# Outputs next to the following transposed scores, masks behind them, and VectorE's second-tile work later, in a two-layer conditioned attention kernel

## The chip, the cores and the metric

One NeuronCore of a Trainium2 chip runs the kernel. The metric is the device time of one execution in microseconds (us). An execution is one launch of the whole program: two transformer layers over four batch rows, all weights and inputs read from HBM, the result written back.

## The reference

The input `x` is (4, 256, 256): four rows of 256 tokens with 256 channels, with a condition vector of 256 per row.

```python
# layer 0, per row: adaptive norm, 16 query heads on 4 key heads of 16, a fixed sparse mask
h = (x - mu) * rsqrt(var + 1e-5) * (1 + scale) + shift      # scale, shift = t_emb @ W_ada.T + b_ada
q = h @ Wq.T;  c_kv = h @ Wkd.T;  k = c_kv @ Wku.T;  v = c_kv @ Wvu.T
q, k = rope(q), rope(k)
scores = q . k / sqrt(16), -inf where outside_window and not global, or in a future block of 128
x = x + (softmax(scores) @ v) @ Wo.T
# layer 1: adaptive norm, 16 heads with normed q and k, an additive mask (all zeros in these inputs), an MLP
a = ln(x) * (scale1 + 1) + shift1
q, k, v = a @ Wqkv.T + bias;  qn = q / |q| * exp(min(sml, log 100));  kn = k / |k|
x = x + (softmax(qn . kn + bias) @ v @ Wproj.T + bproj) * gamma1
x = x + (gelu_tanh((ln(x) * (scale2 + 1) + shift2) @ Wfc1.T + bfc1) @ Wfc2.T + bfc2) * gamma2
```

## The kernel before

The order of the work on each engine is written out by hand; the engines meet through semaphores that count. No engine looks ahead: it runs its own list from top to bottom and stands at each `wait_ge` until the count is there.

**Units.** Attention is cut into eight units `k` of 0 to 7: units 0 to 3 are the four rows in layer 0, units 4 to 7 the four rows in layer 1. In the code `n = k + 1`, `nn = k + 2`, `p = k - 1`, and `layer(k)` is `k // 4`. A unit has four groups `g` of four heads. The four heads of a group lie in four slots of 32 partitions. For each group TensorE does these steps, spread over the lists of the unit so that other work stands between them:

- `scores(k, g)` (products at L1044, masks at L1026): queries against keys, four heads in four PSUM banks. Only their row maxima are used: VectorE's `maxima` (L725) writes them, negated, into `stack` as one more query feature.
- `shifted_queries(k, g)` (L1057): two transposes of the stacked queries with their maxima. ScalarE copies them to `q2` (`take_shifted`, L501).
- `scores_T(k, g)` (products at L1078, masks at L1068): keys against these queries, so the scores come transposed and with the maximum subtracted. ScalarE's `exps` (L507) turns them into `prob`, two heads at a time (`a` is 0 or 1).
- `outputs(k, g)` (L1096): values, with a column of ones, against `prob`. ScalarE copies the result (`take_outputs`, L512).
- `transposed_outputs(k, g)` (L1103): two transposes of it, from which VectorE's `divide` (L732, L737) makes `o`.

Of the shapes, both scores use 32 rows by 128 columns of the array at a time, outputs 128 rows by 32 columns, and everything else the whole array.

**Masks.** In layer 0 the fixed mask `hide` is brought into the bank by a product with the identity, in bf16, before the products of the scores are added to it: 324 columns a bank for scores, 384 for transposed scores. In layer 1 the mask is an input. VectorE and TensorE count its entries that aren't zero, TensorE reads the flag after unit 2 (`plain_flag`) and takes a branch without masks if there are none, as with these inputs.

**Banks.** PSUM has eight banks. Six form three pairs, given out in turn by `pair_order` (L73); a use waits until the use three places before it has been consumed (`take_pair`, L913): scores by `maxima`, transposed scores by `exps`. One bank (`OB`) holds the outputs, the transposed queries and the transposed outputs. One bank (`XB`) is shared by normed rows, projections, fills and gathered outputs, in the order of `xb_order` (L48): each of its uses waits until ScalarE has taken the one before. In that order `norm nn` stands directly ahead of `fill n 0`.

**Fills.** `fill(n, f)` (L1001) transposes a part of the stacked queries and keys of the next unit, and ScalarE copies them to `qk` and `qr` (`take_fill`, L490, L491, L496). A layer 1 unit has four fills of four transposes; its last, `fill(k, 3)`, lies within the unit itself. A layer 0 unit has three. `fill(n, 0)` also needs all stacked heads of unit `n`.

**Preparing heads.** For a layer 0 unit VectorE's `rope_stack(n, t)` (L681 to L691) turns the heads of token tile `t` (two tiles of 128 tokens) in five operations: two products with the sine and cosine tables and sums into `stack`. `prepare(n, t)` calls it, or `head_squares` for layer 1. GpSimd meanwhile adds biases, makes values and splits the MLP weights into high and low parts (`split_w`, L378, L380), in units 0 to 3.

**Order around the change.** In TensorE's unit: transposed scores of group 0, scores of group 2, outputs of group 0, `fill(k, 3)` in layer 1, transposed scores of group 1, the projection of the unit before, the transposed norm (L971) of `nn`, shifted queries of group 2, scores of group 3, outputs of group 1, `fill(n, 0)`, transposed outputs of group 1, transposed scores of group 2, a projection of `nn` (L995), and so on to group 3. On ScalarE `take_norm(nn)` (L465, two operations) stands behind `take_shifted(k, 2)`. On VectorE a unit ends with the maxima of unit `n`'s group 1, `prepare(nn, 1)` and the division of group 3.

Of the kernel before, what the change touches and what calls it, by code (L numbers as in the profile page):

```python
# [5 lines left out]
P = 128  # L6
# [123 lines left out]
def build(nc, x, condT, w_adaT, w_ada1T, b_adaT, b_ada1, wqT, wkd, wkuvT, woT, wqkvT, q_bias, v_bias,  # L130
# [6 lines left out]
    with ctx:  # L137
# [308 lines left out]
        def _(act):  # L446
# [71 lines left out]
            def unit(k):  # L518
# [8 lines left out]
                take_outputs(k, 0)  # L527
                if layer(k) == 1:
                    take_fill(k, 3)

                exps(k, 1, 0)
# [3 lines left out]
                take_outputs(k, 1)  # L535
                if n < UNITS:
                    take_fill(n, 0)

# [57 lines left out]
        def _(dve):  # L596
# [191 lines left out]
            def unit(k):  # L788
                n, nn, p = k + 1, k + 2, k - 1
                maxima(k, 2, 0)  # L790
                maxima(k, 2, 1)
                if n < UNITS and layer(n) == 1:
                    head_norms_newton()
                    head_norms_scale()
# [35 lines left out]
                prepare(nn, 1)  # L830
# [62 lines left out]
        def _(pe):  # L893
# [126 lines left out]
            def open_scores(k, g, masked):  # L1020

                first = [take_pair("s", k, g, a) for a in range(2)]
                banks = [first[j // 2] + j % 2 for j in range(GROUP)]
                if layer(k) == 0:
                    for bank in banks:
                        mm(ps[:, bank, 0:NT * SPAN], ident_b[:], hide[:, 0, 0:NT * SPAN], start=True, stop=False)  # L1026
                elif masked:
                    for bank in banks:
                        for a, part in enumerate((bias_hi, bias_lo)):
                            mm(ps[:, bank, :], ident_r[:], part[:, 0].rearrange("p t k -> p (t k)"), start=a == 0, stop=False)  # L1030
                return banks
# [29 lines left out]
            def scores_T(k, g, masked):  # L1061
# [4 lines left out]
                if L == 0:  # L1066
                    for bank in banks:
                        mm(ps[:, bank, 0:3 * P], ident_b[:], hide[:, 1, :], start=True, stop=False)  # L1068
                elif masked:
                    for bank in banks:  # L1070
                        for a, part in enumerate((bias_hi, bias_lo)):
                            mm(ps[:, bank, :], ident_r[:], part[:, 1].rearrange("p t q -> p (t q)"), start=a == 0, stop=False)
                opened = L == 0 or masked
# [267 lines left out]
```

## Time and profile before

| | |
|---|---|
| median of 3 runs | 271.96 us (270.91 to 273.3) |
| the profiled execution | 272.12 us |
| its span, first to last instruction | 269.8 us |
| TensorE busy | 254.3 us (94%), 2456 products |
| VectorE busy | 184.8 us (69%) |
| ScalarE busy | 142.5 us (53%) |
| GpSimd busy | 79.2 us (29%) |
| granted TensorE clock, mean | 0.987 |
| chain that ended last | TensorE 81%, VectorE 11%, issue 4%, ScalarE 3% |

The span begins with some 20 us of loads and set-up. Units 0 to 3 run from about 25 to 125 us, units 4 to 7 to about 220 us, and the MLP of the four rows fills the rest. Rows of a list in order of time read: start, duration (merged over the count at the end of the row), engine, line, operation, what it writes and reads, shape; in brackets the idle time before it and what released it. A product's end is modelled, so durations of TensorE's rows overlap: the distance between two starts is what a block takes. A row of busy time by stretch reads: the stretch, its length, then for each engine its busy time and number of instructions, the granted TensorE clock as a share of full, and the share and rate of the DMA engines.

### The profile page before, as it was taken

How to read it: one execution, taken by the hardware profiler on the slowest of the kernel's cores; microseconds unless marked ns; L12 is line 12 of the kernel's file. 1: busy time of each engine (PE TensorE's matmuls, PEld its weight loads, DVE VectorE, ACT ScalarE, POOL GpSimd, SP SyncE). 2: the span in 40 equal slices, each digit the busy share in tenths (PEclk: the TensorE clock that was granted, in tenths of full speed). 3: DMA queues.
4: the chain of work that ended last, by engine and by line, in shares of the span. 5: the costliest groups of instructions: out<-in, count | busy, mean ns of one | idle time of the engine just before them, and what ended most of it. 6: DMA issues, size and time to landing. Idle time of an engine off the chain costs nothing.

```text
span 269.8 us, 6177 instructions
## 1 busy us (share of the span) xinstructions
PE 254.3 (94%) x2456; PEld 176.8 (66%) x2456; DVE 184.8 (69%) x511; ACT 142.5 (53%) x260; POOL 79.2 (29%) x130
## 2 busy tenths in 40 slices
PE   8988899999979999999999999999879899999995
PEld 2745466576646656765665565567456588999995
DVE  2378455866892555756887888799965757977482
ACT  2143455446434544555777777777777475235150
POOL 3320940491978122312424230341300211200000
PEclk9799999999997999999999999999999999999999
DMA  6994043005000000000000000000000000101011
GB/s 194 350 324 107 0 186 131 1 2 158 1 0 2 1 2 2 0 2 0 2 0 2 4 0 1 2 2 0 2 0 4 0 2 0 41 0 41 0 39 46
DMA packets 8205, 11.16 MB, mean 41 GB/s; under 512 B 1512, under 2 KB 7024, under 8 KB 8048
## 3 DMA queue, kind: packets, MB, share of 16 engines
q1 hardware_dynamic: 7472, 10.67, 12.1%
q8 instruction: 22, 0.36, 0.6%
q10 hardware_dynamic: 704, 0.08, 0.2%
q14 instruction: 7, 0.06, 0.1%
HBM read 9.69 MB, written 1.06 MB: 40 GB/s over the span
## 4 chain that ended last, share of the span: by engine, by line
PE 81%; DVE 11%; issue 4%; ACT 3%; POOL 0%; DVEq 0%
PE ps L995 12%; PE ps L1078 10%; PE ps L1096 9%; PE ps L1216 9%; PE ps L1202 7%; PE ps L1044 6%; PE ps L1126 5%; PE ps L1001 5%; DVE stack L725 5%; PE ps L1103 4%; PE ps L1068 4%; PE ps L1057 3%; PE ps L1026 3%; PE ps L971 2%; PE ps L1113 2%
## 5 line engine op out<-in xcount | busy, mean ns | idle before, releaser
L725 DVE TENSOR_REDUCE stack<-ps 128x2 f32<-128x324 f32 (+1 forms) x128 | 67.5, 586 | 29.4 <-PE ps L1044 29.3
L507 ACT ACTIVATE prob<-ps 128x768 f32<-128x768 f32 (+1 forms) x64 | 55.2, 914 | 28.3 <-PE ps L1078 28.3
L1078 PE MATMUL ps<-q,qk 32*128 32x256 f32 (+1 forms) x512 | 33.3, 374 | 0.1
L1096 PE MATMUL ps<-prob,vaug 128*32 128x256 f32 (+1 forms) x512 | 31.5, 364 | 1.4 <-issue 0.5
L1078 PEld LDWEIGHTS ps<-q,qk 32*128 32x128 f32 x512 | 23.2, 184 | 10.3 <-issue 9.5
L341 POOL TENSOR_SCALAR var_eps<-mv 128x2 f32<-128x2 f32 x12 | 2.6, 221 | 91.8 <-DVE mv L661 91.8
L564 ACT ACTIVATE prob<-ps,bfc_sb 128x256 f32<-128x256 f32 x32 | 14.5, 477 | 23.9 <-PE ps L1202 23.6
L995 PE MATMUL ps<-wqkv_sb,hT 128*128 128x512 f32 (+1 forms) x64 | 23.0, 492 | 0.0
L1096 PEld LDWEIGHTS ps<-prob,vaug 128*32 128x32 f32 x512 | 13.9, 110 | 13.0 <-issue 6.0
L501 ACT ACTIVATE q<-ps 128x256 f32<-128x256 f32 x32 | 12.2, 382 | 16.6 <-PE ps L1057 16.4
L512 ACT ACTIVATE oT_raw<-ps 128x256 f32<-128x256 f32 x32 | 12.3, 383 | 13.0 <-PE ps L1096 13.0
L1202 PE MATMUL ps<-h_hi,w_lo 128*128 128x256 f32 x64 | 18.7, 292 | 0.0
L1216 PE MATMUL ps<-w_hi,g_lo 128*128 128x256 f32 x64 | 18.5, 289 | 0.0
L1216 PE MATMUL ps<-w_hi,g_hi 128*128 128x256 f32 x64 | 18.1, 283 | 0.0
L1202 PE MATMUL ps<-h_hi,w_hi 128*128 128x256 f32 x64 | 18.1, 283 | 0.0
L1216 PE MATMUL ps<-w_lo,g_hi 128*128 128x256 f32 x64 | 18.1, 283 | 0.0
L1202 PE MATMUL ps<-h_lo,w_hi 128*128 128x256 f32 x64 | 18.1, 283 | 0.0
L732 DVE RECIPROCAL den<-ps 128x8 f32<-128x8 f32 x32 | 6.5, 203 | 16.7 <-PE ps L1103 16.5
L1001 PE MATMUL ps<-ident,stack 128*128 128x128 f32 x104 | 17.4, 287 | 0.2
L1001 PEld LDWEIGHTS ps<-ident,stack 128*128 128x128 f32 x104 | 11.0, 141 | 6.9 <-issue 3.4
L1057 PE MATMUL ps<-ident,stack 128*128 128x128 f32 x64 | 13.0, 286 | 2.7 <-DVE o L737 2.5
L465 ACT ACTIVATE hT<-ps,adaT 128x256 f32<-128x256 f32 x24 | 12.2, 561 | 5.3 <-DVE adaT L612 5.3
(123 smaller groups left out, 511.3 us busy)
## 6 DMA issues: line engine op xcount, KB each, us to landing
w_ada_sb<-in_w_ada1T SPq DMA_DIRECT2D x1, 1536.0 KB, 8.9
w_ada_sb<-in_wfc1T SPq DMA_DIRECT2D x1, 1024.0 KB, 5.7
gamma<-gamma_dram SPq DMA_DIRECT2D x1, 1024.0 KB, 7.3
w_ada_sb<-in_wfc2T SPq DMA_DIRECT2D x1, 1024.0 KB, 5.6
wqkv_sb<-in_wqkvT SPq DMA_DIRECT2D x2, 384.0 KB, 9.2
out<-xs SPq DMA_DIRECT2D x3, 256.0 KB, 2.1
xs<-in_x SPq DMA_DIRECT2D x2, 256.0 KB, 3.7
w_ada_sb<-in_w_adaT SPq DMA_DIRECT2D x1, 512.0 KB, 4.2
```

Of the source, the lines that this page charges most:

```text
L507: nc.scalar.activation(prob[:, g % 2, 2 * a:2 * a + 2, 0:cols], ps[:, bank:bank + 2, 0:cols], ACT.Exp, scale=scale).then_inc(exp_done, 1)
L564: nc.scalar.activation(gT[:, f, :], ps[:, bank, col:col + T], ACT.Gelu_apprx_tanh, bias=bfc1_sb[:, f:f + 1]).then_inc(gelu_done, 1)
L725: nc.vector.tensor_reduce(stack[:, k % 2, :, GROUP * g + 2 * a + j, D], ps[:, bank_of(*use) + j, 0:cols].rearrange("p (t k) -> p t k", t=N ...
L995: last = mm(ps[:, bank, col:col + n1 - n0], hT[:, c, t * P:(t + 1) * P], w[:, c, n0:n1], start=c == 0, stop=c == NC - 1)
L1001: last = tr(ps[:, bank, at * T + t * P:at * T + (t + 1) * P], stack[:, n % 2, t, first:first + GROUP, :].rearrange("p h s -> p (h s)"), id ...
L1044: last = mm(ps[:, bank, col:col + k1 - k0], queries[slot(j), t * P:(t + 1) * P], keys_of[slot(j), k0:k1], start=not opened, stop=not opene ...
L1057: last = tr(ps[:, OB, T + t * P:T + (t + 1) * P], stack[:, k % 2, t, GROUP * g:GROUP * (g + 1), :].rearrange("p h s -> p (h s)"), ident[:])
L1078: last = mm(ps[:, bank, col:col + T - q0], qk[slot(j), key_at(k, g), kt * P:(kt + 1) * P], q2[slot(j), g % 2, q0:T], start=not opened, sto ...
L1096: last = mm(ps[slot(j), OB, q0:T], vaug[L][:, k % 2, kt, j if L == 0 else GROUP * g + j, :], prob[:, g % 2, j, kt * T:kt * T + T - q0], st ...
L1126: last = mm(ps[:, bank, t * C:(t + 1) * C], oT[:, c, t * P:(t + 1) * P], w[:, c, :], start=c == 0, stop=c == NC - 1)
L1202: last = mm(ps[:, bank, col:col + T], w[:, c, f * P:(f + 1) * P], h[:, i % 2, c, :], start=c == 0 and w is w1_lo, stop=c == NC - 1 and h i ...
L1216: last = mm(ps[:, FC2_BANK + t, 0:C], g[:, f, t * P:(t + 1) * P], w[:, f, :], start=f == 0 and g is g_lo, stop=f == NF - 1 and w is w2_lo)
```

## The change

On TensorE, in every unit: the transposed scores of group 1 stand directly behind the outputs of group 0, and `fill(k, 3)` of layer 1 behind both. `fill(n, 0)` goes ahead of the outputs of group 1, and the transposed scores of group 2 directly behind these outputs, with the transposed outputs of group 1 after them. In the transposed scores the masks come behind the products instead of ahead of them. In the scores of layer 0 the two pairs of banks are taken one after the other, each followed by its own masks, instead of both first. ScalarE's list follows TensorE's order: the first exponentials of group 1 ahead of `take_fill(k, 3)`, `take_fill(n, 0)` ahead of the outputs of group 1. On VectorE the second-tile heads of units 2 and 3 (layer 0) are turned behind the first two maxima of the unit before theirs instead of ahead of the last division of the unit before that.

```diff
 # ScalarE, unit(k)
                 take_outputs(k, 0)
+
+                exps(k, 1, 0)
                 if layer(k) == 1:
                     take_fill(k, 3)
-
-                exps(k, 1, 0)
                 exps(k, 1, 1)
                 take_shifted(k, 2)
                 take_norm(nn)
-                take_outputs(k, 1)
                 if n < UNITS:
                     take_fill(n, 0)
+                take_outputs(k, 1)
 # VectorE, unit(k)
                 maxima(k, 2, 0)
                 maxima(k, 2, 1)
+                if k > 0 and layer(n) == 0:
+                    prepare(n, 1)
...
                     maxima(n, 1, 0)
                     maxima(n, 1, 1)
-                prepare(nn, 1)
+                if nn < UNITS and layer(nn) == 1:
+                    prepare(nn, 1)
                 if n < UNITS:
                     divide(k, 3)
 # TensorE, open_scores(k, g, masked)
-                first = [take_pair("s", k, g, a) for a in range(2)]
-                banks = [first[j // 2] + j % 2 for j in range(GROUP)]
-                if layer(k) == 0:
-                    for bank in banks:
-                        mm(ps[:, bank, 0:NT * SPAN], ident_b[:], hide[:, 0, 0:NT * SPAN], start=True, stop=False)
+                banks = []
+                for a in range(2):
+                    first = take_pair("s", k, g, a)
+                    for bank in (first, first + 1):
+                        if layer(k) == 0:
+                            mm(ps[:, bank, 0:NT * SPAN], ident_b[:], hide[:, 0, 0:NT * SPAN], start=True, stop=False)
...
+                        banks.append(bank)
 # TensorE, scores_T(k, g, masked)
-                if L == 0:
-                    for bank in banks:
-                        mm(ps[:, bank, 0:3 * P], ident_b[:], hide[:, 1, :], start=True, stop=False)
...
                         last = mm(ps[:, bank, col:col + T - q0], qk[slot(j), key_at(k, g), kt * P:(kt + 1) * P],
-                                  q2[slot(j), g % 2, q0:T], start=not opened, stop=not opened or kt == NT - 1)
-                        if kt == NT - 1 and j % 2 == 1:
+                                  q2[slot(j), g % 2, q0:T], start=kt == 0, stop=kt == NT - 1 and not closed)
+                        if kt == NT - 1 and j % 2 == 1 and not closed:
+                            last.then_inc(st_written, 1)
+
+                if L == 0:
+                    for j, bank in enumerate(banks):
+                        last = mm(ps[:, bank, 0:3 * P], ident_b[:], hide[:, 1, :], start=False, stop=True)
+                        if j % 2 == 1:
                             last.then_inc(st_written, 1)
 # TensorE, unit(k, masked)
                 outputs(k, 0)
+
+                scores_T(k, 1, masked)
                 if layer(k) == 1:
                     fill(k, 3)
-
-                scores_T(k, 1, masked)
                 transposed_outputs(k, 0)
...
                 scores(k, 3, masked)
-                outputs(k, 1)
                 if n < UNITS:
                     fill(n, 0)
-
+                outputs(k, 1)
+
+                scores_T(k, 2, masked)
                 transposed_outputs(k, 1)
-                scores_T(k, 2, masked)
                 if nn < UNITS:
                     project_qkv(nn, 0)
```

## Rows read from the trace of the kernel before

**Rows 1.** Busy time by stretch (stretch, length, busy time and instructions of each engine, clock), unit 4

```profile
131.24:154.57 23.33, 23.23 (x226) 14.31 (x225) 19.41 (x50) 17.36 (x31) 7.10 (x9) 1.00 0.01 2
```

**Rows 2.** TensorE in order of time (start, duration, operation), border of units 1 and 2

```profile
77.23 0.44 PE L1103 MATMUL ps<-ident,oT_raw 128*128 128x128 f32 x2
78.28 0.71 PE L1026 MATMUL ps<-hide,ident_b 128*128 128x324 bf16 x4 [0.62 <-ACT prob L507]
...
80.73 0.66 PE L1057 MATMUL ps<-ident,stack 128*128 128x128 f32 x2 [1.03 <-DVE o L737]
...
85.44 0.44 PE L1103 MATMUL ps<-ident,oT_raw 128*128 128x128 f32 x2
```

**Rows 3.** TensorE in order of time, border of units 0 and 1

```profile
52.86 0.71 PE L1026 MATMUL ps<-hide,ident_b 128*128 128x324 bf16 x4 [0.62 <-ACT prob L507]
```

**Rows 4.** TensorE in order of time, first masks of unit 0's group 2

```profile
27.77 0.71 PE L1026 MATMUL ps<-hide,ident_b 128*128 128x324 bf16 x4 [1.09 <-ACT prob L507]
```

**Rows 5.** TensorE in order of time, masks ahead of a full transpose, set-up of unit 0

```profile
21.93 0.71 PE L1026 MATMUL ps<-hide,ident_b 128*128 128x324 bf16 x4 [0.50 <-DVE stack L725]
22.48 0.38 PE L1001 MATMUL ps<-ident,stack 128*128 128x128 f32 x2
```

**Rows 6.** TensorE in order of time, scores of group 3 in unit 1

```profile
60.43 0.71 PE L1026 MATMUL ps<-hide,ident_b 128*128 128x324 bf16 x4
61.07 0.78 PE L1044 MATMUL ps<-qk 32*128 32x128 f32 x16
61.78 0.86 PE L1096 MATMUL ps<-prob,vaug 128*32 128x256 f32 x16
```

**Rows 7.** TensorE in order of time, groups 1 and 2 of unit 4

```profile
139.89 0.51 PE L1044 MATMUL ps<-qr 32*128 32x256 f32 x8
140.44 1.07 PE L1096 MATMUL ps<-prob,vaug 128*32 128x256 f32 x16
141.44 0.66 PE L1001 MATMUL ps<-ident,stack 128*128 128x128 f32 x4
...
145.27 0.38 PE L1057 MATMUL ps<-ident,stack 128*128 128x128 f32 x2
145.59 0.51 PE L1044 MATMUL ps<-qr 32*128 32x256 f32 x8
...
146.71 1.07 PE L1096 MATMUL ps<-prob,vaug 128*32 128x256 f32 x16
147.71 1.15 PE L1078 MATMUL ps<-q,qk 32*128 32x256 f32 x16
...
150.78 0.38 PE L1057 MATMUL ps<-ident,stack 128*128 128x128 f32 x2
```

**Rows 8.** Busy time by stretch, three turns of heads, and a low clock

```profile
46.49:47.95 1.46, 1.46 (x11) 1.06 (x9) 1.43 (x6) 1.25 (x3) 0.00 (x0) 1.00 0.00 0
...
50.75:53.76 3.01, 2.39 (x32) 1.50 (x34) 2.98 (x6) 1.51 (x2) 2.85 (x5) 1.00 0.00 0
76.17:80.07 3.90, 2.92 (x40) 1.78 (x38) 3.87 (x7) 1.51 (x2) 3.74 (x6) 1.00 0.00 0
80.73:84.58 3.85, 3.85 (x27) 2.10 (x27) 1.47 (x4) 1.36 (x3) 3.61 (x7) 0.57 0.02 4
```

**Rows 9.** TensorE in order of time, start of unit 3

```profile
107.88 0.71 PE L1026 MATMUL ps<-hide,ident_b 128*128 128x324 bf16 x4
...
112.61 0.44 PE L1103 MATMUL ps<-ident,oT_raw 128*128 128x128 f32 x2
```

**Rows 10.** ScalarE in order of time, the normed rows of unit 4's turn

```profile
140.28 1.01 ACT L465 ACTIVATE hT<-ps,adaT 128x256 f32<-128x256 f32 x2
```

**Rows 11.** ScalarE in order of time, the normed rows of unit 1's turn

```profile
60.91 1.01 ACT L465 ACTIVATE hT<-ps,adaT 128x256 f32<-128x256 f32 x2
```

**Rows 12.** TensorE and VectorE in order of time, division of group 1 in unit 6

```profile
188.66 0.44 PE L1103 MATMUL ps<-ident,oT_raw 128*128 128x128 f32 x2
...
189.79 0.20 DVE L732 RECIPROCAL den<-ps 128x8 f32<-128x8 f32 x1
```

More of the change, by code:

```diff
@@ L1020, in open_scores @@
             def open_scores(k, g, masked):
-                first = [take_pair("s", k, g, a) for a in range(2)]
-                banks = [first[j // 2] + j % 2 for j in range(GROUP)]
-                if layer(k) == 0:
-                    for bank in banks:
-                        mm(ps[:, bank, 0:NT * SPAN], ident_b[:], hide[:, 0, 0:NT * SPAN], start=True, stop=False)
-                elif masked:
-                    for bank in banks:
-                        for a, part in enumerate((bias_hi, bias_lo)):
-                            mm(ps[:, bank, :], ident_r[:], part[:, 0].rearrange("p t k -> p (t k)"), start=a == 0, stop=False)
+                banks = []
[4 more added lines that the diff above has]
+                            mm(ps[:, bank, 0:NT * SPAN], ident_b[:], hide[:, 0, 0:NT * SPAN], start=True, stop=False)
+                        elif masked:
+                            for b, part in enumerate((bias_hi, bias_lo)):
+                                mm(ps[:, bank, :], ident_r[:], part[:, 0].rearrange("p t k -> p (t k)"), start=b == 0,
+                                   stop=False)
+                        banks.append(bank)
                 return banks
@@ L1065, in scores_T @@
                 banks = [first[j // 2] + j % 2 for j in range(GROUP)]
-                if L == 0:
-                    for bank in banks:
-                        mm(ps[:, bank, 0:3 * P], ident_b[:], hide[:, 1, :], start=True, stop=False)
[L1069 to L1073, printed above, removed]
+                closed = L == 0 or masked
                 pe.wait_ge(shifted_taken, NG * k + g + 1)
@@ L1078, in scores_T @@
                         last = mm(ps[:, bank, col:col + T - q0], qk[slot(j), key_at(k, g), kt * P:(kt + 1) * P],
-                                  q2[slot(j), g % 2, q0:T], start=not opened, stop=not opened or kt == NT - 1)
-                        if kt == NT - 1 and j % 2 == 1:
+                                  q2[slot(j), g % 2, q0:T], start=kt == 0, stop=kt == NT - 1 and not closed)
[5 more added lines that the diff above has]
+                        if j % 2 == 1:
+                            last.then_inc(st_written, 1)
+                elif masked:
+                    for j, bank in enumerate(banks):
+                        for a, part in enumerate((bias_hi, bias_lo)):
+                            last = mm(ps[:, bank, :], ident_r[:], part[:, 1].rearrange("p t q -> p (t q)"), start=False,
+                                      stop=a == 1)
+                        if j % 2 == 1:
                             last.then_inc(st_written, 1)
```

## The prediction

> **What bounds the kernel now.** I first read busy time by stretch, for the steady part of layer 1. One unit takes 23.33 us there and TensorE is busy in 23.23 of them, VectorE in 19.41, ScalarE in 17.36 [rows 1]. So in layer 1 TensorE's queue is the bound, and whatever is put into it, a product or a wait, goes to the end one for one. Then I read TensorE's instructions in order of time. The durations in that view overlap, because a product's end is modelled; every length below is the distance from one start to the next. In layer 0 the same view shows the queue full, but for three places where a unit begins and TensorE waits for ScalarE's exponentials or VectorE's division: at 77 to 85 us [rows 2], at 52.86 [rows 3] and at 27.77 [rows 4].
>
> **What a change of tile shape costs.** TensorE runs three shapes: full products (transposes, masks, projections), 32-row products (both scores) and 32-column products (outputs). Four masks of scores take 0.55 us ahead of a full transpose (21.93 to 22.48) [rows 5], and 0.64 ahead of 32-row scores (60.43 to 61.07) [rows 6]: a change of shape costs 0.09 there. The same products take 5.38 us in the order of group 1 (139.89 to 145.27) and 5.19 in that of group 2 (145.59 to 150.78) [rows 7], so order alone is worth up to 0.19. I take 0.15 for a change removed, because the product behind a border seems to start slowly too, and keep 0.09 and 0.19 as bounds. Going straight from outputs to transposed scores (146.71 to 147.71) is no cheaper than going from outputs to a transpose (140.44 to 141.44), both 1.00 us [rows 7]. So standing together saves nothing as such; only the count of changes matters. The Trainium skill ("TensorEngine Tiling (Array Packing)", Key Properties) says that a change of tiling mode drains the engine; by that rule too an outputs-to-scores border still counts as one, and the trace agrees.
>
> **1. Mask behind the transposed scores (layer 0, 16 groups).** Before: outputs, mask, products, transpose is three changes; after, two. Nothing is added: the same four mask products run. Twelve groups are not touched by point 4; three of them open a unit and are counted in point 3. 9 x -0.15 = **-1.35 us**. Layer 1 has no mask here (the flag says plain), so nothing.
>
> **2. Pairs taken singly (scores, layer 0).** It pays only where TensorE stands at the second pair: at 27.77 and 52.86, and at 78.28, each time on ScalarE's exponentials [rows 2 to 4]. Two of four masks, 0.3 us, now run ahead of that wait. For unit 0 that is **-0.3**; the two others are in point 3. The mask behind helps here again: the first pair's mask is done two products sooner, so its exponentials start some 0.4 us sooner.
>
> **3. Second-tile heads of units 2 and 3 turned later.** They are five VectorE operations. Beside idle GpSimd they take 1.46 us, beside a busy one 3.01 and 3.90 [rows 8]. Before, they stand ahead of the last division of the unit, which TensorE needs for its transposed queries (80.73, "<-DVE o") [rows 2]. Price of the border of units 1 and 2: transposed outputs at 77.23, next ones at 85.44 [rows 2]. From masks to transposed outputs it is 78.28 to 85.44, 7.16 us; the same series in unit 3, unhindered, is 107.88 to 112.61, 4.73 [rows 9]. That is 2.43 lost, and 0.78 more ahead of the masks (1.05 instead of 0.27): 3.2 us. Of the 2.43, 1.03 is the wait that ended at 80.73 [rows 2]; the other 1.4 is TensorE's clock, granted at 0.57 of full in the 3.85 us from 80.73 [rows 8], so mostly at 1.2 GHz instead of 2.4. With the division first, TensorE waits only for the exponentials, and that wait shrinks by 0.3 (point 2) and 0.4 (earlier mask): some 0.25 stays. Gain 3.0, and 0.15 of point 1: **-3.1 us**. Border of units 0 and 1: the row at 52.86 shows 0.62 idle on the exponentials, and TensorE stood some 0.15 before it counts as idle [rows 3], as at 78.28 (also 0.62, and 0.78 by starts) [rows 2]. 0.78 lost, 0.25 stays, with 0.15 of point 1 **-0.7**.
> Where the work goes: behind the first two maxima of units 1 and 2, ahead of the division of group 0. In unit 1 VectorE does 1.7 us of maxima and 3.0 of heads from the end of the scores, TensorE meanwhile 3.5 us of transposes, outputs and products up to the input of that division: it is reached about 1.2 us late, and behind it stand the count of the mask, the residual and the maxima of group 3. TensorE needs the division only for the transposed queries of group 2, after a projection and a transpose, some 2.2 us later. In unit 2 it just fits if the heads take 3 us; if they take 3.9, TensorE waits 0.7. I take nothing, because GpSimd there does only the splitting of weights, as beside the 3.01; bounds 0 and +0.7 for each unit. The Trainium skill ("SBUF — State Buffer", Who interferes with whom) says that a VectorE operation with two SBUF inputs and a GpSimd one that reads SBUF exclude each other for a whole instruction; GpSimd splits weights at the new place as well, so by it the long form moves along and isn't cured. The 1.46 against 3.01 agrees.
>
> **4. The fill before outputs, group 1 (all units but the last).** This speaks against the change. The fill needs the shared bank, which ScalarE frees only after two operations on the normed rows. They start at 140.28 and take 1.01 us, so to 141.29 [rows 10]; the fill stands at 141.44 today [rows 7], covered by the outputs (1.00 us). After: scores end at 140.43, the fill can start at 141.34, TensorE idles 0.91. Without that wait the new series is the one that group 2 has already: 145.59 to 150.78, 5.19 us, against 5.38. So -0.19 + 0.91 = +0.72, twice (units 4 and 5): **+1.45 us**. In layer 0 scores have masks and take longer: they end at 61.78 [rows 6], while ScalarE is done at 60.91 + 1.01 = 61.92 [rows 11], so the wait is 0.20; with -0.15 of the mask and -0.10 of the reordering it is -0.05 x 4 = **-0.2**. In unit 6 VectorE is the bound, and its division of group 1 now gets its input later: wait, fill, outputs, scores (0.91 + 0.59 + 1.00 + 1.08) instead of outputs and fill (1.57), 2.0 us later. It had 0.8 to spare (transposed outputs from 188.66, read at 189.79, of which they run 0.35) and the h split, the statistics and two maxima stand behind it [rows 12]: **+1.2**. In units 4 and 5 the division comes 2.0 us later too, but VectorE has 3.9 us to spare per unit [rows 1] and only statistics stand behind it until the next scores: nothing. ScalarE's own reorder of the same step adds no wait: its fill stands behind the normed rows already. No DMA and nothing on GpSimd's or SyncE's queue is moved.
>
> **5. Transposed scores before fill 3, group 0, layer 1 (4 units).** Before, four changes of shape up to the projection; after, three: -0.15 x 4 = **-0.6**. Cover: the maxima that free the second pair end just before the earlier start, and ScalarE is idle for a quarter of the unit [rows 1], so fill 3 between its two exponentials fits. If it did not, the transpose of the normed rows would wait for it, at most its 1.0 us.
>
> **Sum.** -1.35 - 0.3 - 3.1 - 0.7 - 0.2 in layer 0 is -5.65; +1.45 + 1.2 - 0.6 in layer 1 is +2.05; together -3.6. The profiled execution took 272.12 us (span 269.8), so 268.5 for it; the median of the three runs, 271.96, is 0.16 lower. Forecast **268.4 us**.
>
> **Rivals.** (a) The border gain is cut: the heads meet a busier GpSimd at the new place, the division is late in both units (+0.7 each), and enough idle time stays for the clock to fall once more (+1.4). Against it: the low clock came only after two stalls in a row. 268.4 + 2.7 is 271.1 at the worst, 270.4 with one late division. Nearly the same time comes if the mask behind its products saves nothing (-1.8 lost). (b) ScalarE frees the bank in time after all, and the 0.91 is not paid: three waits in layer 1 and four of 0.2 in layer 0 fall away, 264.9. Its order in the queue speaks against it. (c) Slower: the idle time ahead of the fill lowers the clock in layer 1. Price 1.4 each, as from 80.73 [rows 8]; units 4, 5, 6 and one more stall of unit 6 make +5.6, 274.0. It decides once a second stall follows the first closely, as at 78.28 and 80.73; the window from 50.75, with the stall of 52.86 in it, shows the clock full [rows 8], and units 4 and 5 have one stall each.
>
> **How the numbers follow.** Forecast 0.60, (a) with its neighbour 0.25, (b) 0.08, (c) 0.07. A change under 1% (2.7 us) can't be told from none, so faster begins at 269.2. Faster: 0.58 of the forecast's chance and (b), 0.66; slower (c), 0.07; the rest, 0.27, within. The forecast's own range is 267.5 to 269.6, from the bounds of point 3 and 0.5 either way in unit 6. To hold 8 in 10 it reaches up to (a), 271.1, and down to 266.3, where 0.19 for each change of shape (-0.6), half the price of unit 6 (-0.6) and half the wait in units 4 and 5 (-0.9) would lead together.
>
> **What would show it.** Right: masks behind the 32-row products and 0.66 us long; transposed queries at the border of units 1 and 2 no longer released by "DVE o", and TensorE's clock full from 76 to 84 us; the fill of group 1 released by ScalarE's normed rows, 0.9 us idle in units 4 and 5; a unit of 23.9 instead of 23.33. Wrong: no idle time ahead of that fill, a low clock after 130 us, or the transposed queries of group 2 waiting for VectorE in units 1 and 2.

## The result, and where the time went

The changed kernel takes 270.63 us in the median of 20 runs (268.35 to 273.92), against 272.09 of 20 runs of the kernel before on the same chip: ratio 0.9935, 95% interval 0.9906 to 0.9963. That is 1.5 us less, where 3.6 less was forecast; the time lies inside the range, the change under 1%. Run again in twelve executions the changed kernel took 270.1 (ratio 0.9956, 0.9924 to 0.9988) and an unchanged copy of the kernel before 271.97 (ratio 1.0037, 1.0009 to 1.0064). The ratios leave out the few executions that lie more than 1.5% above the fastest of their kernel, so a ratio need not be the quotient of two medians. The copy has no edit at all, and yet its interval leaves out 1: two sets of executions of one kernel lie 1 us apart here, so a difference of that size between two times says nothing by itself.

The profiled execution took 268.35 us, 3.8 less than the one before, which looks like the forecast. It is not. This is its page: busy time and shares by engine, then the granted clock in 40 slices.

```profile
span 266.1 us, 6162 instructions
...
PE 247.3 (93%) x2456; PEld 175.8 (66%) x2456; DVE 186.3 (70%) x511; ACT 142.3 (53%) x260; POOL 79.6 (30%) x130
...
PEclk9999999999999999999999999999999999999999
```

Its busy time by stretch, in the columns of [rows 1], for unit 4 and for the border of units 1 and 2 (the clock is the 1.00 near the end; by starts unit 4 runs from 124.90 to 148.86, 23.96 us):

```profile
124.90:148.81 23.91, 22.81 (x226) 14.23 (x225) 19.62 (x50) 17.24 (x31) 7.08 (x9) 1.00 0.01 2
...
76.00:84.00 8.00, 7.70 (x95) 5.81 (x92) 5.84 (x13) 4.17 (x8) 7.45 (x13) 1.00 0.01 3
```

TensorE's clock is full here. In the profiled execution before it was at half twice, in the set-up and at the border of units 1 and 2 [rows 8]; in the repeat of the same kernel only in the set-up, and in the repeat of the changed kernel only in unit 6. The same stretches, first before, then its repeat, then the changed kernel's repeat:

```profile
9.00:12.40 3.40, 3.40 (x10) 2.00 (x10) 1.68 (x9) 1.02 (x2) 1.42 (x4) 0.50 1.04 346
80.70:84.00 3.30, 3.27 (x24) 1.96 (x25) 1.50 (x4) 1.23 (x3) 3.06 (x7) 0.50 0.02 5
```

```profile
9.90:13.30 3.40, 3.40 (x8) 1.79 (x6) 2.10 (x11) 0.71 (x2) 2.10 (x5) 0.50 1.01 400
79.40:83.20 3.80, 2.74 (x38) 1.53 (x30) 2.81 (x8) 1.37 (x3) 3.56 (x7) 1.00 0.02 4
```

```profile
192.60:195.90 3.30, 3.30 (x26) 1.96 (x30) 1.95 (x4) 1.84 (x4) 0.00 (x0) 0.50 0.02 5
```

So three pieces differ between executions of one and the same kernel, and have to be taken out before two traces are compared: (i) the clock in the set-up, whose code is the same in all kernels of this study up to unit 0's first fill. That fill starts at 20.6 to 21.1 us in the seven traces with a low clock at 9 to 14 us, at 19.1 to 19.4 in the seven without: 1.7 us or so. (ii) The clock at a border of units: outputs of unit 1's group 3 to those of unit 2's group 1 take 14.63 us in the profiled execution before and 13.27 in the repeat, 1.36 apart. (iii) The end: from the last outputs to the end of the span 51.94 to 52.02 us in eight of the fourteen traces and 53.54 to 54.06 in the six others, with the same products in between. TensorE's last product ends 48.9 us after the last outputs in all fourteen, so piece (iii) lies behind it, where only the last sums and the store of the result are left. Pieces (i) and (ii) make most of the profiled pair's distance: 2.0 us of its 3.8 lie ahead of unit 0's first outputs (30.08 against 28.07; 0.35 of them belong to the change, as below), 1.36 at the border. The Trainium skill ("TensorE: Matmul & The Clock Gate", Part 1) says that the clock's monitor runs free of the kernel, so that one kernel finds its changes of clock at differing points; the two executions of the kernel before agree.

What the queues do is best read between starts of TensorE's blocks of outputs, 32 in a run. "Way" is from the first outputs of unit 0 to the last of unit 7; all in us, one profiled execution each.

| kernel | way | unit 0 to 4 | border 0/1 | border 1/2 | unit 4 to 7 | unit 7 | median of all runs (ratio) |
|---|---|---|---|---|---|---|---|
| before, profiled | 187.67 | 104.39 | 5.96 | 7.36 | 67.66 | 15.62 | 272.09 |
| before, repeat | 186.32 | 103.04 | 5.97 | 6.85 | 67.66 | 15.62 | 271.97 (1.0037) |
| changed | 186.04 | 100.06 | 5.10 | 5.98 | 70.20 | 15.78 | 270.63 (0.9935) |

The change gains 2.98 in layer 0 and gives back 2.70 in layer 1; against an execution without the low clock at the border only 0.28 is left, and 0.35 in unit 0's opening (below). The executions agree: those with a mean granted clock of 1.000 span 266.7 to 268.3 us before (five, four of them up to 267.1) and 266.1 to 266.6 changed (seven), and at 0.994 the commonest spans are 268.3 to 268.5 before (9 of 19) and 267.6 to 267.8 changed (6 of 9), some 0.6 apart both times. The medians lie 1.5 and 1.9 apart. The rest, about 1 us, I put down to how often an execution has one of the three pieces; that is not shown, and it is no more than the copy of the kernel before differs from its own series. Nor is it shown that the change makes a low clock rarer: a mean granted clock of 0.990 or less, as in the profiled execution before (0.987), stands in 12 of the 63 other executions of the kernel before that have one on record, and in 8 of 32 of the changed kernel.

Where layer 1 gives it back: TensorE in order of time in unit 4 (start, duration, what; in brackets idle time and releaser), to be read against [rows 7], and ScalarE's normed rows, against [rows 10].

```profile
133.40 0.51 PE L1049 MATMUL ps<-qr 32*128 32x256 f32 x8
134.94 0.63 PE L1004 MATMUL ps<-ident,stack 128*128 128x128 f32 x4 [1.04 <-ACT hT L465]
135.50 1.07 PE L1108 MATMUL ps<-prob,vaug 128*32 128x256 f32 x16
136.50 1.15 PE L1077 MATMUL ps<-q,qk 32*128 32x256 f32 x16
```

```profile
133.78 1.02 ACT L465 ACTIVATE hT<-ps,adaT 128x256 f32<-128x256 f32 x2
```

The fill follows the scores by 1.54 us, not 0.54, and is released by ScalarE's normed rows, in units 4, 5 and 6 alike. In units 6 and 7 the late input of VectorE's divisions and maxima costs more. TensorE there, then VectorE in unit 6:

```profile
186.66 0.41 PE L1062 MATMUL ps<-ident,stack 128*128 128x128 f32 x2 [0.72 <-DVE o L737]
...
189.81 1.15 PE L1077 MATMUL ps<-q,qk 32*128 32x256 f32 x16 [0.71 <-issue]
...
205.84 1.15 PE L1077 MATMUL ps<-q,qk 32*128 32x256 f32 x16 [0.63 <-DVE stack L725]
```

```profile
185.98 0.21 DVE L732 RECIPROCAL den<-ps 128x8 f32<-128x8 f32 x1 [1.32 <-PE ps L1115]
...
188.45 1.26 DVE L725 TENSOR_REDUCE stack<-ps 128x2 f32<-128x512 f32 x2
```

VectorE stands 1.32 us for the division's input, which it did not have to wait for with the old order of group 1. The wait for that division at 186.66 is 0.72 instead of 0.28, and the maxima behind it end at 189.71, right ahead of the transposed scores at 189.81. The profile names no releaser for that wait ("issue"); that it is the pair of banks which these maxima free is read from the times. Two more waits there are nothing new, 0.94 us for the division of group 2 and 0.79 at the next scores: they are as long in the kernel before, where the scores ahead of these (190.04 in its repeat) also wait 0.47, which is gone.

And one stall in layer 0 is new. In order of time: TensorE at the border of units 1 and 2, then VectorE, then GpSimd ahead of it.

```profile
71.42 0.86 PE L1108 MATMUL ps<-prob,vaug 128*32 128x256 f32 x16
73.08 0.94 PE L1077 MATMUL ps<-q,qk 32*128 32x256 f32 x16 [0.81 <-DVE stack L725]
73.95 0.82 PE L1084 MATMUL ps<-hide,ident_b 128*128 128x384 bf16 x4
```

```profile
62.07 0.21 DVE L732 RECIPROCAL den<-ps 128x8 f32<-128x8 f32 x1 [1.77 <-PE ps L1115]
...
68.56 0.48 DVE L681 TENSOR_TENSOR raw_a<-raw,rope 128x320 f32<-128x320 f32 x1
68.95 1.62 DVE L684 TENSOR_TENSOR raw_b<-raw,rope 128x160 f32<-128x160 f32 x2
...
71.36 0.75 DVE L691 TENSOR_TENSOR stack<-raw_a,raw_b 128x64 f32<-128x64 f32 x1
72.03 0.14 DVE L647 TENSOR_SCALAR plain_flag<-ps 1x1 int32<-1x1 f32 x1
72.10 1.68 DVE L725 TENSOR_REDUCE stack<-ps 128x2 f32<-128x324 f32 x4
```

```profile
65.78 6.25 POOL L425 TENSOR_TENSOR bg<-out_bias_sb,gamma 128x256 f32<-128x256 f32 x8
```

The transposed scores want the second pair of banks, which the maxima at 72.10 free. These stand behind the first-tile heads of unit 3, 3.5 us long beside GpSimd's products, and all of VectorE's list is late since it stood 1.77 us for the division's input at 62.07.

### The profile page after: what moved, and what is told of

Its sections match the earlier page's. It is cut to its first block, busy times and chain, and to the rows that moved or that the text cites. A ratio compares the mean times of both kernels' runs of the same rounds, so it can differ in the third digit from the quotient of the medians.

```text
span 266.1 us, 6162 instructions
## 1 busy us (share of the span) xinstructions
PE 247.3 (93%) x2456; PEld 175.8 (66%) x2456; DVE 186.3 (70%) x511; ACT 142.3 (53%) x260; POOL 79.6 (30%) x130
## 4 chain that ended last, share of the span: by engine, by line
PE 75%; DVE 13%; ACT 5%; issue 5%; POOL 1%; DVEq 0%; POOLq 0%
PE ps L1077 11%; PE ps L998 9%; PE ps L1108 9%; PE ps L1228 8%; PE ps L1214 8%; PE ps L1138 5%; PE ps L1004 5%; PE ps L1049 4%; PE ps L1084 4%; DVE stack L725 4%; PE ps L1062 3%; PE ps L1115 3%; ACT hT L465 2%; PE ps L974 2%; PE ps L1030 2%
## 5 line engine op out<-in xcount | busy, mean ns | idle before, releaser
L507 ACT ACTIVATE prob<-ps 128x768 f32<-128x768 f32 (+1 forms) x64 | 55.8, 916 | 26.7 <-PE ps L1084 14.6
L1108 PE MATMUL ps<-prob,vaug 128*32 128x256 f32 (+1 forms) x512 | 30.9, 358 | 1.2 <-issue 0.5
L564 ACT ACTIVATE prob<-ps,bfc_sb 128x256 f32<-128x256 f32 x32 | 14.5, 477 | 23.9 <-PE ps L1214 23.6
L669 DVE TENSOR_SCALAR xn<-xs,mv,rstd 128x256 f32<-128x256 f32 x24 | 12.0, 541 | 4.9 <-POOL rstd L344 4.8
```

Of the source, the lines that this page charges most:

```text
L507: nc.scalar.activation(prob[:, g % 2, 2 * a:2 * a + 2, 0:cols], ps[:, bank:bank + 2, 0:cols], ACT.Exp, scale=scale).then_inc(exp_done, 1)
L564: nc.scalar.activation(gT[:, f, :], ps[:, bank, col:col + T], ACT.Gelu_apprx_tanh, bias=bfc1_sb[:, f:f + 1]).then_inc(gelu_done, 1)
L1108: last = mm(ps[slot(j), OB, q0:T], vaug[L][:, k % 2, kt, j if L == 0 else GROUP * g + j, :], prob[:, g % 2, j, kt * T:kt * T + T - q0], st ...
```

## The experiments

Each is the kernel before or the changed one with an edit; the medians are of its own runs, the ratio against the kernel before in the same series. The series ran on three chips, where the kernel before had medians of 271.04 us (the two repeats, heads alone, the changed kernel with group 1 as before), 272.59 (masks alone, the two orders alone, scores moved) and 270.82 (the others), so rows of different series are compared by their ratios. The table holds what the blocks of outputs show, as above.

| kernel | way | unit 0 to 4 | border 0/1 | border 1/2 | unit 4 to 7 | unit 7 | median (ratio, interval) |
|---|---|---|---|---|---|---|---|
| heads later alone | 185.02 | 101.75 | 5.78 | 5.78 | 67.66 | 15.61 | 270.69 (0.9984, 0.9949 to 1.0020) |
| masks behind alone | 184.61 | 101.34 | 5.98 | 6.85 | 67.66 | 15.61 | 267.62 (0.9859, 0.9801 to 0.9918) |
| pairs singly alone | 186.29 | 103.02 | 5.97 | 6.85 | 67.66 | 15.61 | 272.82 (one run) |
| heads, masks, pairs | 181.96 | 98.70 | 5.11 | 5.11 | 67.65 | 15.61 | 266.31 (0.984, 0.9785 to 0.9894) |
| group 0 order alone | 185.70 | 103.03 | 5.98 | 6.85 | 67.21 | 15.46 | 272.09 (one run) |
| group 1 order alone | 190.51 | 103.93 | 5.97 | 7.03 | 70.65 | 15.93 | 275.31 (1.0105, 1.0048 to 1.0162) |
| changed, group 1 as before | 181.35 | 98.68 | 5.11 | 5.10 | 67.20 | 15.47 | 266.64 (0.9799, 0.9745 to 0.9853) |
| the same in layer 1 only | 182.73 | 100.06 | 5.11 | 5.98 | 67.20 | 15.47 | 266.15 (0.9858, 0.9802 to 0.9913) |
| scores moved, fill not | 181.43 | 99.02 | 5.11 | 5.97 | 66.94 | 15.47 | 265.59 (0.9768, 0.9716 to 0.9819) |
| the same but for unit 1 | 180.71 | 98.30 | 5.11 | 5.11 | 66.95 | 15.46 | 264.66 (0.9799, 0.9741 to 0.9857) |

**The kernel before again, and the changed one again.** No edit.

> The kernel before, unchanged, to see how its own executions differ. Theory A (part of the forecast gain belonged to one execution): its set-up and its clock vary from run to run, so fastest runs near 270.8 us have the TensorE clock at 1.00 and others, some 1.4 us longer for each fall, at 0.987 to 0.994; ratio 1.000. Theory B (every execution of it has the low clock at the border of units 1 and 2): all runs show a clock of at most 0.99.

> The changed kernel, unchanged, on the same chip, for a second trace. Theory A (clock and loads vary, the queue does not): ratio 0.990 to 0.996, the distances between TensorE's blocks from unit 0's outputs on as in the first trace but where the clock is low, and the set-up up to 2 us longer in some executions. Theory B (the waits ahead of the fill now lower the clock): low clock somewhere after 130 us in most runs, mean clock 0.987 to 0.994.

Measured: 271.97 and 270.1 us, with the windows and rows above. The low clock of [rows 8] did not come back at the border, while the stalls that the prediction put it down to did, as the starts 78.33 and 80.78 show; and the changed kernel had it in unit 6, where it took 1.5 us from 192.5 us on (group 2 to group 3 6.59 instead of 5.60, group 3 to unit 7 5.20 instead of 4.70). What the clock costs at a place is thus no fixed term of a sum. A low clock after 130 us was also one of the prediction's own signs of being wrong: the repeat has it, the profiled execution not.

```profile
78.33 0.71 PE L1026 MATMUL ps<-hide,ident_b 128*128 128x324 bf16 x4 [0.62 <-ACT prob L507]
...
80.78 0.41 PE L1057 MATMUL ps<-ident,stack 128*128 128x128 f32 x2 [1.03 <-DVE o L737]
```

**Group 1 put back.** The changed kernel with the order of group 1 of before, on both queues:

```diff
+                outputs(k, 1)
                 if n < UNITS:
                     fill(n, 0)
-                outputs(k, 1)
-                scores_T(k, 2, masked)
                 transposed_outputs(k, 1)
+                scores_T(k, 2, masked)
```

> The changed kernel with one part undone: in group 1 outputs stand ahead of the next unit's first fill again, on TensorE and ScalarE, in the order of the kernel before. Theory A (point 4 of the forecast: the wait on the normed rows costs 0.7 us in units 4 and 5 and more in unit 6): 2.5 to 3.3 us faster than the changed kernel, ratio to before 0.981 to 0.986. Rival (the wait is taken up elsewhere): as the changed kernel, 0.993.

Measured: 266.64 us, 2% under the kernel before by the ratio, and a way of 181.35 instead of 186.04. Point 4 of the prediction is the loss, and larger than forecast: 4.7 us of the way, 1.4 in layer 0 and 3.3 in layer 1. The stall at 73.08 is gone with it (border 5.10).

**Group 1's order alone,** put into the kernel before:

> The kernel before with one part of the change alone: in group 1 the next unit's first fill ahead of outputs, and transposed scores of group 2 directly behind these, on ScalarE likewise. Theory A (that part is a loss that the rest of the change has to pay): units 4 and 5 take 23.9 to 24.1 instead of 23.33 us, unit 6 some 1.2 us more, and the delayed division in unit 1 adds up to 0.9 at the border to unit 2; 3 to 4 us slower, ratio 1.010 to 1.016. Rival (the loss needs the other parts): within 0.5% of before.

Measured: 275.31 us, slower by 1%; its way is 4.2 longer than in the repeat of before, 3.0 of it from unit 4 to unit 7. It loses without any other part of the change. The stall at the border of units 1 and 2 is there as well, with the heads still at their old place:

```profile
76.68 0.81 PE L1068 MATMUL ps<-hide,ident_b 128*128 128x384 bf16 x4 [0.83 <-DVE stack L725]
```

**Heads later alone.**

```diff
                 maxima(k, 2, 1)
+                if k > 0 and layer(n) == 0:
+                    prepare(n, 1)
...
-                prepare(nn, 1)
+                if nn < UNITS and layer(nn) == 1:
+                    prepare(nn, 1)
```

> The kernel before with one part of the change alone: second-tile heads of units 2 and 3 turned behind the first two maxima of the unit before theirs. Theory A (the border of units 1 and 2 always loses 1.0 to 1.8 us on the division, and 1.4 more by the clock in some executions only): 1.2 to 2.5 us faster than before, ratio 0.991 to 0.996. Rival (the clock falls there in every execution): 2.5 to 3.2 us faster, 0.988 to 0.991.

**Masks behind alone** (`scores_T` as changed, nothing else).

> The kernel before with masks behind the products in the transposed scores alone. Theory A (a change of shape costs 0.15 us, and the first pair's exponentials start earlier): 0.15 us less in each free group of layer 0, and the stall on the exponentials at the border of units 0 and 1 shorter by 0.4; 1.8 to 2.8 us faster, ratio 0.990 to 0.994. Rival (products and masks of one bank wait for each other): no less per group, ratio 1.000.

**Pairs singly alone** (`open_scores` as changed, nothing else).

> The kernel before with the pairs of the scores in layer 0 taken singly, nothing else. Forecast's step: 0.3 us at each of the three places where TensorE stands at the second pair: the outputs of group 3 in unit 0 to those of group 0 in unit 1 5.67 us instead of 5.97, unit 1 to unit 2 6.55 instead of 6.85, and the first outputs of unit 0 0.3 earlier. Rival: the division of VectorE ends last at the two borders, so 5.97 and 6.85 stay, and only unit 0's start gains.

**All three together.**

> The kernel before with three edits together: second-tile heads later, masks behind the transposed scores, pairs taken singly; both group orders as before. Theory A (at the borders of units 0, 1 and 2 TensorE meets two late inputs, VectorE's division and ScalarE's exponentials, so the heads alone and the masks alone leave the other one standing, and only together do they bring 0.87 and 1.75 us): outputs of unit 0's group 3 to unit 1's group 0 5.10 us, of unit 1 to unit 2 5.10 us; unit 0 to unit 4 98.7 us; layer 1 as before, 67.66; time about 267.2 us (266.3 to 268.5). Theory B (the gains add up, those of the heads alone 0.19 and 1.07, those of the masks alone nothing): 5.78 at both borders, unit 0 to unit 4 about 100.3, time about 268.6.

Measured, at the borders 0/1 and 1/2: heads alone 5.78 and 5.78, masks alone 5.98 and 6.85 (nothing), pairs alone 5.97 and 6.85 (nothing), together 5.11 and 5.11. Whether the heads with only one of the other two would do was not tried. The heads alone make the way 1.30 us shorter, but the time does not show it (ratio 0.9984, 0.9949 to 1.0020), where 1.2 to 2.5 us was expected. TensorE meets two late inputs there. First the kernel with the heads alone, where ScalarE's wait is left; then that with the masks alone, where the wait for the exponentials shrank by 0.17 and the one for the division grew by 0.32; then all three, with neither:

```profile
76.42 0.71 PE L1029 MATMUL ps<-hide,ident_b 128*128 128x324 bf16 x4 [0.62 <-ACT prob L507]
...
77.77 0.44 PE L1060 MATMUL ps<-ident,stack 128*128 128x128 f32 x2
```

```profile
75.59 0.71 PE L1026 MATMUL ps<-hide,ident_b 128*128 128x324 bf16 x4 [0.45 <-ACT prob L507]
...
78.36 0.41 PE L1057 MATMUL ps<-ident,stack 128*128 128x128 f32 x2 [1.35 <-DVE o L737]
```

```profile
73.86 0.97 PE L1030 MATMUL ps<-hide,ident_b 128*128 128x324 bf16 x4
74.76 0.78 PE L1049 MATMUL ps<-qk 32*128 32x128 f32 x16
75.47 0.44 PE L1062 MATMUL ps<-ident,stack 128*128 128x128 f32 x2
```

Away from the borders the masks bring 0.15 where outputs stand ahead of them (6.27 to 6.12, 6.42 to 6.27, 6.24 to 6.09), and 0.10 from group 1 to group 2 (6.80 to 6.70), where a full transpose stands ahead and the count of changes stays the same; 1.70 in layer 0. So not all of a border's 0.15 is its change of shape; what the 0.10 is was not tried. The median of the masks-alone kernel, 267.62, is better than its way explains (1.7 us less than in the repeat of before): in its four executions the mean granted clock was 0.998 to 1.000, which is luck of four runs as far as these show. The pairs taken singly bring 0.35, from unit 0's first fill to its first outputs (8.95 us instead of 9.30). TensorE there, in the repeat of the kernel before and then with the pairs singly:

```profile
20.82 0.65 PE L1001 MATMUL ps<-ident,stack 128*128 128x128 f32 x4
...
25.04 0.81 PE L1068 MATMUL ps<-hide,ident_b 128*128 128x384 bf16 x4 [0.46 <-DVE stack L725]
...
28.45 0.78 PE L1044 MATMUL ps<-qk 32*128 32x128 f32 x16
```

```profile
21.13 0.66 PE L1001 MATMUL ps<-ident,stack 128*128 128x128 f32 x4
...
25.35 0.81 PE L1070 MATMUL ps<-hide,ident_b 128*128 128x384 bf16 x4 [0.76 <-DVE stack L725]
...
28.03 0.45 PE L1027 MATMUL ps<-hide,ident_b 128*128 128x324 bf16 x2 [0.62 <-ACT prob L507]
28.41 0.78 PE L1046 MATMUL ps<-qk 32*128 32x128 f32 x16
```

The transposed scores' masks come 4.22 us after the fill in both. The second fill is 0.36 earlier with the pairs singly, as the masks ahead of it no longer wait for the second pair, but a longer wait at the transposed scores takes that up (0.76 instead of 0.46). The gain arises at the masks of [rows 4]: the exponentials come no sooner, 6.05 us after the fill in both, but two of the four masks now run ahead of the wait, so the scores behind them start 7.28 us after the fill instead of 7.63. Masks behind the products bring nothing here (9.30 us with the masks alone).

**Group 0's order alone.**

```diff
                 outputs(k, 0)
-                if layer(k) == 1:
-                    fill(k, 3)
                 scores_T(k, 1, masked)
+                if layer(k) == 1:
+                    fill(k, 3)
```

> The kernel before with transposed scores of group 1 ahead of the fill of layer 1 alone (one look). Theory A (one change of shape less): outputs of group 0 to outputs of group 1 5.81 instead of 5.96 us in units 4, 5 and 6. Rival (standing together saves more than the change of shape): under 5.7. Rival (ScalarE's fill comes late for the normed rows): 5.96 or more.

Measured: outputs of group 0 to those of group 1 5.81 us instead of 5.96 in units 4 to 7, 0.15 each, and nothing else moved; the way is 0.62 shorter. Its one run, 272.09 us, has a low clock in the set-up and the long end in it.

**Group 1 put back in layer 1 only.** It splits point 4's loss.

> The changed kernel with the order of group 1 (on TensorE and ScalarE) put back in layer 1 only; layer 0 keeps the fill ahead of the outputs. It splits the cost of that order between the layers. Theory A (the 0.9 us wait for the normed rows in units 4 and 5, and VectorE's late division in units 6 and 7, cost 3.0 us; layer 0 loses 1.4, of which 0.88 is the stall at the border of units 1 and 2): from the first outputs of unit 4 to those of unit 7 67.2 us instead of 70.2, from unit 0 to unit 4 100.1 as in the changed kernel, the border of units 1 and 2 still 5.98; time about 267.1 us (266.3 to 268). Theory B (the late division in layer 0 is what costs, and layer 1's wait is mostly covered elsewhere): the time stays above 269.

Measured: unit 0 to 4 100.06 and border 1/2 5.98, as in the changed kernel; unit 4 to 7 67.20 instead of 70.20. So layer 1 costs 3.0 up to unit 7 and 0.3 in it, layer 0 1.38, of which 0.88 is the stall at the border and 0.5 the four groups (0.12 each). The times can't settle that split: the ratio is 0.9858 against 0.9799 with layer 0 put back as well. That goes the way of the 1.38 us between their ways, but the two come from different chips and six runs each, and their intervals overlap.

**The scores moved, the fill not.** Group 1's outputs, the fill as before, then the transposed scores of group 2 ahead of the transposed outputs, in units 0 to 5:

```diff
                 outputs(k, 1)
                 if n < UNITS:
                     fill(n, 0)
-                transposed_outputs(k, 1)
-                scores_T(k, 2, masked)
+                if k < UNITS - 2:
+                    scores_T(k, 2, masked)
+                    transposed_outputs(k, 1)
+                else:
+                    transposed_outputs(k, 1)
+                    scores_T(k, 2, masked)
```

> A version meant to beat both: the changed kernel with outputs ahead of the fill in group 1, but transposed scores of group 2 directly behind the fill and ahead of the transposed outputs in units 0 to 5. Theory A (order of shapes is worth up to 0.19 us, the delayed division of group 1 costs where VectorE is late): units 4 and 5 take 22.95 to 23.05 instead of 23.18 in the version with the old order; the border of units 1 and 2 loses up to 0.9; ratio to before 0.979 to 0.983. Rival (the division's delay costs nothing): 0.976 to 0.979.

Measured: 265.59 us. Group 1 to group 2 is 6.57 instead of 6.70, and 6.09 and 6.20 instead of 6.28 in units 4 and 5, but the stall at the border of units 1 and 2 is back (5.97). The ratio, 0.9768, lies where the rival had it, by which the division's delay costs nothing; the border shows that it costs 0.87 there. TensorE in unit 4:

```profile
134.44 1.07 PE L1108 MATMUL ps<-prob,vaug 128*32 128x256 f32 x16
135.44 0.66 PE L1004 MATMUL ps<-ident,stack 128*128 128x128 f32 x4
136.03 1.15 PE L1077 MATMUL ps<-q,qk 32*128 32x256 f32 x16
137.11 0.44 PE L1115 MATMUL ps<-ident,oT_raw 128*128 128x128 f32 x2
```

Both orders change shape three times from the outputs to the projection, so the 0.13 of layer 0 and the 0.07 and 0.18 of units 5 and 4 are not the price of a change removed. In unit 4 the starts show where the 0.18 lies. The transposed outputs take 0.27 us ahead of the projection (137.11 to 137.38) instead of 0.37 ahead of transposed scores (136.05 to 136.42 with group 1 as before). The projection takes 1.72 instead of 1.82 when it does not stand directly behind transposed scores. What a change costs thus hangs on the blocks on both sides of it.

**The same, but unit 1's transposed outputs first.** The test of what makes that stall.

```diff
-                if k < UNITS - 2:
+                if k < UNITS - 2 and k != 1:
                     scores_T(k, 2, masked)
                     transposed_outputs(k, 1)
```

> The fastest version so far (outputs of group 1 ahead of the fill as before; transposed scores of group 2 directly behind them in units 0 to 5) with the transposed outputs of group 1 first again in unit 1 alone. Theory A (in unit 1 VectorE has no slack, and the later division of group 1 makes the maxima of unit 2's scores 0.88 us late): outputs of unit 1's group 3 to unit 2's group 0 5.10 us instead of 5.97, all the rest as in that version, so about 264.8 us (263.8 to 266). Theory B (the 0.88 comes from the heads of unit 3's first tile beside GpSimd's products, whatever the division does): 5.97 stays and the time is 265.6 or 0.1 above.

Measured: border 5.11, way 180.71, the shortest of all and 5.3 us shorter than the changed kernel's. The median is 264.66 us (263.16 to 266.88), the lowest too, but its ratio, 0.9799, is not lower than the 0.9768 of the kernel ahead of it, on another chip, with intervals that overlap; the 0.7 us between their ways can't be seen in the times. VectorE, GpSimd and TensorE there:

```profile
60.18 0.21 DVE L732 RECIPROCAL den<-ps 128x8 f32<-128x8 f32 x1
...
68.24 0.93 DVE L681 TENSOR_TENSOR raw_a<-raw,rope 128x320 f32<-128x320 f32 x1
...
70.55 0.22 DVE L691 TENSOR_TENSOR stack<-raw_a,raw_b 128x64 f32<-128x64 f32 x1
...
70.88 1.70 DVE L725 TENSOR_REDUCE stack<-ps 128x2 f32<-128x324 f32 x4
```

```profile
63.88 5.87 POOL L425 TENSOR_TENSOR bg<-out_bias_sb,gamma 128x256 f32<-128x256 f32 x8
```

```profile
71.14 0.86 PE L1108 MATMUL ps<-prob,vaug 128*32 128x256 f32 x16
71.93 0.94 PE L1077 MATMUL ps<-q,qk 32*128 32x256 f32 x16
```

The division no longer stands idle for its input, so VectorE's list and with it GpSimd's products are early against TensorE's: they end at 69.75, while the heads are under way, and the heads take 2.5 us (68.24 to 70.77) instead of 3.5. The delay of the division makes the stall: taking it away here takes the stall away, and putting it into the kernel before brought the stall (76.68). The length of the heads beside GpSimd is how a part of it arises, not a cause of its own.

## Why the prediction was right and wrong, step by step

The forecast was -3.6 us, and the median moved by -1.5. Two traces freed of the three pieces show -0.63 (way -0.28, unit 0's opening -0.35).

- **Point 1, masks behind:** held: nine times 0.15 was forecast, 1.32 measured in those nine, and 0.38 more in the four groups of point 4. The count was one short: point 3 books the mask of two borders, not of three, and the group left out, in unit 0's opening, gained nothing. The rule that outputs next to scores save nothing as such held too: with masks and fill as they were, putting them together (group 0's order alone) gave 0.15, the one change of shape that it removes. The Trainium skill ("TensorEngine Tiling (Array Packing)", Key Properties) has the drain at each change of mode; the runs agree and put 0.15 us on a change removed. That only the count of changes matters did not hold: at an equal count the order was worth 0.10 (masks in group 2) and 0.07 to 0.18 (scores moved), and the 0.19 of [rows 7], taken as a bound for one change, lies between two orders of four changes each.
- **Point 2, pairs singly:** held in unit 0, in size and place: 0.35 for 0.3, at the masks of [rows 4]. Its other part did not: with the mask behind the products ScalarE's exponentials were to start 0.4 sooner, but in unit 0 they came no sooner, and at the border of units 1 and 2 the wait for them shrank by 0.17.
- **Point 3, the step that failed first.** Its waits were sized well: -1.74 measured at the border of units 1 and 2 against 1.7 (3.1 without the clock), and -0.86 at units 0 and 1 against 0.7, but only with masks, pairs and heads together. The 1.4 for the low clock was read from one execution and booked as certain; the repeat of the same kernel does not have it, and most executions of that kernel have a higher mean clock than the profiled one, as counted above. Unit 2's division was in time as taken (81.01, the transposed queries not waiting for it).
- **Points 3 and 4 at unit 1, missed:** +0.88. I had weighed a late division only for its reader on TensorE, the transposed queries. Its reader was in time; but the list behind the division ran on late to the end of the unit, and there the maxima free a pair of banks that TensorE wants. For group 0's division the prediction named what stands behind it, up to the maxima of group 3. For the division of group 1, which this stall comes from, it had a term in layer 1 only and none in layer 0, and it followed neither of the two to the maxima of the next unit.
- **Point 4, units 4 and 5:** +0.79 each measured (12.88 against 12.09 us for both groups) against 0.72; the unit is 23.96 for a forecast 23.9. The wait itself was 1.00 us (1.54 instead of 0.54) for 0.91. In layer 0 it was 0.22 for 0.20. There the sum is +0.03 in each unit against -0.05 (groups 1 and 2 together 12.95 against 13.07 us, of which 0.15 is point 1's).
- **Point 4, unit 6 and 7, mis-sized:** unit 6 lost 1.42 (1.27 with the 0.15 of point 5) against 1.2, and unit 7 0.31 against nothing, because it has no fill but does have the new order of scores and transposed outputs, with a wait of its own for maxima (0.63 at 205.84). In unit 6 0.77 is what units 4 and 5 lose too, and 0.65 comes between groups 2 and 3 (5.60 instead of 4.95).
- **Point 5:** held, 0.15 in each of four units.

Put together: from the forecast's -3.6, 1.4 for the clock, 0.88 for the stall and 0.53 for units 6 and 7 leave about -0.8, against -0.63 in the traces. Of the rivals, (a) had this sign and size, a border gain that is cut, but by another division than the ones it named: unit 1's group 1. That the median, 270.63, fell near its 270.4 is luck: (a) lets the clock fall again in the changed kernel, while the traces show the kernel before without the low clock. (b) is out: the wait was there three times. (c)'s mechanism, a low clock after two stalls in a row in layer 1, was seen once, in unit 6 of the repeat, at 1.5 us, and not in the profiled execution with the same stalls.

## What to carry to other kernels

Before a term is booked from one execution, and the clock above all, look whether a second execution of the same kernel has it; and compare traces between two like blocks, not from end to end. A delay on an engine that is not the bound must be followed past its first reader to the next place where the bound engine meets that queue. When two late inputs meet at one border, each cure alone can measure nothing; test them together before one is dropped.

## What was not expected of the hardware

The length of the end varied by 1.6 us or more with the same work (51.94 to 52.02 or 53.54 to 54.06 us from the last outputs), and the clock in the set-up by 1.7, neither tied to an edit. VectorE's rotary products took 3.5 us wholly beside GpSimd's two-input products and 2.5 partly beside them, as [rows 8] had it for other GpSimd work.
